# A transformer layer on 8 cores: products for the first maxima in twos, and another order of the sums in the first K and Q tiles

### What is the reference?

```python
q, k, v = split_heads(x @ wq + bq), split_heads(x @ wk + bk), split_heads(x @ wv + bv)
scores = jnp.einsum('bhqd,bhkd->bhqk', q, k) * scaling + adj[:, None, :, :]
ctx = jnp.einsum('bhij,bhjd->bhid', jax.nn.softmax(scores, axis=-1), v)
attn_out = ctx.transpose(0, 2, 1, 3).reshape(b, n, d) @ wo + bo
h = _rmsnorm(x + attn_out, alpha1, gamma1)
ff = jax.nn.silu(h @ w1 + b1) @ w2 + b2
out = _layernorm(x + _rmsnorm(h + ff, alpha2, gamma2))
```

### What does the change do?

The M units that went one in each of the steps -5, -4, -3 and -2 go in twos, in the steps -5 and -3; `units_at` serves all engines, so VectorE's reductions move with them. The lower part of V's weights (`LO_SPLITS`, on VectorE) is made at the end of step -4 and no longer at the end of step -3. In the first K and Q tiles (i = 0, first batch) the nine products of each are grouped differently into the three parts, which alternate between K and Q: K's product of x's lower part of chunk 1 moves from its second part to the head of its third; Q's first part has the upper weights with both parts of x, the lower weights of chunk 0 move to the head of its second part, and the Q tile has no waits for x of its own.

```diff
+M_ALONE = {-M_AHEAD: slice(0, 2), 1 - M_AHEAD: slice(0, 0), 2 - M_AHEAD: slice(2, 4), 3 - M_AHEAD: slice(0, 0)}
+
+
 def units_at(s):
+    if s in M_ALONE:
+        return M_UNITS[M_ALONE[s]]
     return M_UNITS[max(s + M_AHEAD, 0):max(s + M_AHEAD + 1, 0)] + (X_UNITS[s:s + 1] if s >= 0 else [])
...
-        HI_SPLITS, LO_SPLITS = {-8: (3,), -7: (4,), -4: (WV,), WO_HI: (WO,)}, {-8: (3,), -6: (4,), -3: (WV,)}
+        HI_SPLITS, LO_SPLITS = {-8: (3,), -7: (4,), -4: (WV,), WO_HI: (WO,)}, {-8: (3,), -6: (4,), -4: (WV,)}
...
-                    product_by_part(bank[:], by_chunk if (i, b) == (0, 0) else [
+                    k_first = [by_chunk[0], by_chunk[1][:2], by_chunk[1][2:] + by_chunk[2]]
+                    q_first = [[(None, [(wh[:, 0, cols], hi[:, 0, :]), (wh[:, 0, cols], lo[:, 0, :])])],
+                               [(w_lo_there, [(wl[:, 0, cols], hi[:, 0, :])]), (None, [(wh[:, 1, cols], hi[:, 1, :]), (wl[:, 1, cols], hi[:, 1, :])])],
+                               by_chunk[1][2:] + by_chunk[2]]
+                    product_by_part(bank[:], (k_first if kind == "K" else q_first) if (i, b) == (0, 0) else [
```

### Where does the old version spend its time?

The page is one execution under the profiler, slowest core; times in us unless marked ns, Lnnn a source line. Parts: engine busy times, 40 slices in busy tenths (PEclk is TensorE's granted clock), DMA queues, the critical chain, the costliest instruction groups (busy, mean ns, idle before and its releaser), DMA issues.

```text
span 251.4 us, 3706 instructions; the slowest of 8 cores (250.4 to 251.4 us)
## 1 busy us (share of the span) xinstructions
PE 242.7 (97%) x1299; PEld 182.1 (72%) x1299; DVE 186.9 (74%) x410; ACT 122.5 (49%) x235; POOL 73.9 (29%) x95
## 2 busy tenths in 40 slices
PE   8999999999999999999999999999999999999990
PEld 8667746665556664665545788899999888899990
DVE  4498697788768989979995798968576687517554
ACT  4553487536465665748698546641121233331111
POOL 3000364701010046234724430017833420066000
PEclk9999999999999999999999999999999999999997
DMA  5999520041332283222002335484100100000100
GB/s 131 267 266 261 152 38 4 8 134 24 96 104 61 38 195 92 70 65 63 1 4 64 130 100 156 138 173 146 69 31 31 34 33 0 0 3 23 39 31 31
DMA packets 14274, 20.79 MB, mean 83 GB/s; under 512 B 1454, under 2 KB 10160, under 8 KB 14256
## 3 DMA queue, kind: packets, MB, share of 16 engines
q1 hardware_dynamic: 13628, 18.39, 26.6%
q0 software_dynamic: 624, 2.17, 3.7%
q10 hardware_dynamic: 4, 0.00, 0.0%
HBM read 17.38 MB, written 1.57 MB: 75 GB/s over the span
## 4 chain that ended last, share of the span: by engine, by line
PE 90%; DVE 5%; DMA 2%; ACT 1%; issue 1%; SPq 0%; DVEq 0%
PE fill_ps L955 26%; PE score_ps L955 14%; PE score_ps L1047 14%; PE fill_ps L1116 12%; PE ctx_ps L1061 11%; PE ctx_ps L1116 7%; DMA h_rows<-in_L_gnn_wq_dram 2%; PE fill_ps L1018 1%; DVE probs L816 1%; DVE score_ps L806 1%; PE fill_ps L1024 1%; PE fill_ps L1011 1%; PE fill_ps L965 1%; PE score_ps L965 1%; DVE wql L754 0%
## 5 line engine op out<-in xcount | busy, mean ns | idle before, releaser
L668 ACT ACTIVATE probs<-probs 128x512 f32<-128x512 f32 x64 | 38.7, 630 | 28.0 <-DVE probs L816 27.6
L806 DVE CUSTOM_DVE_ANT_0 score_ps<-score_ps,adj_q 128x512 f32<-128x512 f32 x64 | 43.0, 713 | 11.5 <-PE score_ps L1047 11.2
L816 DVE TENSOR_TENSOR probs<-score_ps,adj_k 128x512 f32<-128x512 f32 x64 | 41.1, 684 | 0.7 <-PE score_ps L1047 0.7
L1061 PE MATMUL ctx_ps<-probs,values 128*64 128x512 f32 x128 | 31.1, 606 | 0.0
L1047 PE MATMUL score_ps<-q_parts,k_parts 49*128 49x512 f32 x192 | 28.9, 405 | 0.5 <-DVE probs L816 0.4
L480 POOL TENSOR_TENSOR values<-values,gamma_b 128x384 f32<-128x384 f32 x8 | 8.2, 1020 | 69.5 <-ACT values L634 69.5
L1047 PEld LDWEIGHTS score_ps<-q_parts,k_parts 49*128 49x128 f32 x192 | 16.8, 185 | 6.8 <-DVE probs L816 4.0
L1116 PE MATMUL fill_ps<-w2h,acth 128*128 128x384 f32 x60 | 20.1, 335 | 0.0
L1116 PE MATMUL fill_ps<-w2h,actl 128*128 128x384 f32 x60 | 20.1, 334 | 0.0
L1116 PE MATMUL fill_ps<-w2l,acth 128*128 128x384 f32 x60 | 20.0, 334 | 0.0
L955 PE MATMUL score_ps<-xTh,w1h 128*128 128x512 f32 x48 | 19.0, 396 | 0.0
(11 more groups left out here) (173 smaller groups left out, 532.4 us busy)
## 6 DMA issues: line engine op xcount, KB each, us to landing
raw_ff<-in_L_gnn_w_dram SPq DMA_DIRECT2D x12, 384.0 KB, 3.4
adj_q<-in_adj_dram SPq DMA_DIRECT2D x8, 256.0 KB, 6.1
adj_k<-in_adjT_dram SPq DMA_DIRECT2D x8, 256.0 KB, 8.8
x_in<-in_xT_dram SPq DMA_DIRECT2D x6, 256.0 KB, 9.0
x_res<-in_x_dram POOLq DMA_DIRECT2D x2, 768.0 KB, 6.8
out_dram<-h_rows SPq DMA_DIRECT2D x8, 192.0 KB, 1.9
ctx_rows<-in_x_dram SPq DMA_DIRECT2D x1, 768.0 KB, 9.1
x_res<-in_x_dram SPq DMA_DIRECT2D x1, 768.0 KB, 4.6
```

The costliest lines, as they stand in the source:

```text
L668: act.activation(probs[:, slot, h, :], probs[:, slot, h, :], ACT.Exp).then_inc(exp_done, 1)
L806: dve.tensor_tensor_reduce(out=score_ps[u % 2][h][:], in0=score_ps[u % 2][h][:], in1=adj_q[:, i, :], scale=-1.0, scalar=BIG, op0=ALU.add, ...
L816: dve.tensor_tensor(probs[:, x_no % PROB_SLOTS, h, :], score_ps[u % 2][h][:], adj_k[:, i, :], ALU.add)\
L1061: last = pe.matmul(ctx_ps[HALF * h:HALF * (h + 1), :], values[:, b, kc, HEADS[pair][h], :], probs[:, x_no % PROB_SLOTS, h, :], start=(kc = ...
```

### How long did it take before?

| | |
|---|---|
| time, median of 3 runs | 253.29 us (253.25 to 254.25) |
| profiled execution, its own time | 253.22 us |
| its span on the slowest core | 251.4 us |
| TensorE (PE) busy | 242.7 us, 97% |
| VectorE (DVE) busy | 186.9 us, 74% |
| ScalarE (ACT) busy | 122.5 us, 49% |
| chain that ended last, on PE | 90% of the span |
| granted clock of TensorE, 8 cores | 0.993 to 0.997 |

### Did it help?

Change in run time: +0.92%.

The changed kernel takes 255.44 us (255.09 to 256.75, median of 6 runs), the kernel before 253.25 us beside it: ratio 1.0092, 95% interval 1.0072 to 1.0112. It is 2.2 us slower, where 0.6 us were forecast.

A forecast was written before the change was run, and what follows sets the result against it. TensorE was taken to set the time where the change acts; 1.7 us lost at V1, less 0.7 for the first tiles, less 0.4 for paired units, made 0.6 us slower: 253.9 us, range 253.0 to 254.9.

The forecast's parts named there:

- The wait: TensorE ahead of V1's first part, held by Q1's bank: near 2 us waiting, some 1.7 us later than before.
- the 0.4 us: Maxima's products ahead of the Q1 tile: putting two units in a row saves 0.4 us once.
- The gain of the first tiles: First K and Q tiles: the new order of sums fills TensorE's gap after the first query product, gaining 0.7 us.
- The way to the other side: First tiles gain the full 0.95 us and VectorE's first exponent sums absorb part of the wait: 252.9 us.

The follow-up runs named there:

- the first comparison of the changed kernel: The changed kernel, all parts of the change, measured against the kernel before: 255.44 us beside 253.25 us, ratio 1.0092.
- the second: The changed kernel run again, beside the kernel before and the one with products of zeros in the wait: 256.34 us, ratio 1.0111 to before.

### Why was the prediction wrong?

The direction was right; the size was not: 0.6 us forecast, 2.2 us measured, above the upper end of the range. The main cause of the loss is a wait of 1.9 us of TensorE in a stretch that was full before, ahead of the second V tile (V1), and the fall of TensorE's clock behind it: 1.3 us for the wait, less what the change saves behind the first unit for the maxima, and some 1.4 us more on each core whose clock falls. The prediction gave a loss of over 0.5% a chance of 0.15.

**The wait, right.** The prediction worked out that VectorE would idle for V's upper weights, would then have two units ahead of Q1's lower part, and that V1's first part would start 6.4 us after the read of Q1. In the changed kernel it started 6.41 us after it (25.77 less 19.36), after a wait of 1.90 us where near 2 was forecast. The net of this wait and of the saving by the units in twos was put at 1.7 less 0.4, that is 1.3 us. From the first unit for the maxima to the first for the exponentials the kernel before takes 14.5 us and the changed one 15.8 on every core whose clock stays. The size of the 0.4 us was met partly by luck: a unit alone at 0.43 us and a second one at 0.2 give a saving of 0.2. The two units do take 0.66 us where two single ones took 0.85, which is that 0.2; but the tiles behind them, with no unit between, run closer as well, and from the first unit to the read of Q1 the changed kernel is 0.45 us shorter (5.04 to 5.08 us against 5.49 to 5.54).

**The step that failed: the sum took the wait as lost time alone, with TensorE's clock as before behind it.** The prediction named the 2 us of idle TensorE and gave the products behind them their old durations. On 24 of 48 cores in the first comparison of the changed kernel (six runs of eight cores), and on 33 of 48 in the second, the mean granted clock was 0.990 or less, which no core of the kernel before showed; in the profiled runs these are just the cores whose clock fell behind the wait. There the granted clock of such a core is 0.50 (1.2 GHz) for a little over 3 us, from 0.4 to 1.5 us behind the end of the wait, and the stretch from the first unit for the maxima to the first for the exponentials takes 17.1 to 17.3 us where it takes 15.8 with the clock at 1.00. It is shown by an experiment: with eight products of zeros put into the wait, the wait for VectorE unchanged, the granted clock stayed at 1.00 there on all 16 cores of two profiled runs, none of 160 cores had a mean clock of 0.990 or less, and the time was 254.72 us beside 256.34 for the changed kernel and 253.44 for the kernel before on the same chip. So of the 2.9 us lost there, 1.6 us, the larger part, are the clock's and 1.3 us the wait's, as the net of the change without the fall. How the 2.2 us first measured divide was not taken apart in the same way; half of the cores fell there. On another chip the kernel with the products took 255.34 us beside 253.51 for the kernel before (ratio 1.0058, 1.0024 to 1.0091), though no clock fell; the changed kernel did not run beside it, and single cores ended 1 to 3 us above the rest for reasons that stay open.

**The slowest of eight.** A cost that a core pays with a chance of one half or more was worth more in the time than on the typical core. The median span of all cores rose by 1.1 us from the fall of the clock (252.0 with the products in the wait, 253.1 without), the time by 1.6: in each of the 12 runs of the changed kernel at least three cores had a mean clock of 0.990 or less, and the slowest core was one of them.

The Trainium skill, "TensorE: Matmul & The Clock Gate", section "What's actually happening", says that the window in which the monitor behind the clock looks at the engine's activity is free-running and does not start anew with the kernel. The trace agrees as far as it goes: two cores of one run with waits of 1.90 and 1.89 us behind the same work part ways, one at 0.50 and one at 1.00.

**The gain of the first tiles, too large.** The prediction read 0.7 us from a gap behind the first query product on core 0, the slowest core of the kernel before. With the order of the sums alone changed, the median span of the cores fell by 0.3 us (250.9 to 250.6), and the ratio of the times was 0.9976 (0.9954 to 0.9998), which leaves the size open. The gap differs from core to core: in the kernel before the second query product started 1.02 us after the first on core 0, but 0.31 us after it on core 4 and 0.71 in the median, and with the new order it starts 0.31 to 0.34 us after it everywhere. So the 0.7 us were core 0's alone, and the median core had 0.4 to gain. With 0.3 in place of 0.7 the prediction's own sum gives 1.0 us, against 1.2 us that the median span shows with the clock held up.

**Which part of the change makes the wait.** Neither of its two parts on VectorE alone makes the long one. With units one to a step and V's lower weights early the wait ahead of V1 was 0.21 us and the ratio 1.0005 (0.9967 to 1.0043). With the twos and V's lower weights late, the wait was 1.19 us, ahead of V0's last part, the ratio 1.0042 (1.0009 to 1.0076), and the clock did not fall behind it on any core of the profiled run; of 72 cores three had a mean clock of 0.990 or less, one of them from an earlier stall. Together they make 1.90 us and the fall.

The way to the other side that the prediction gave, 252.9 us with part of the wait absorbed, did not happen: none of the 1.3 us was absorbed up to the first exponentials on any core.

### What carries over to other kernels?

Where a change makes TensorE wait in a stretch that it had filled, price the wait twice: its length, and the products behind it at the lower clock, with the chance that at least one of all cores meets it. Reordering work on a helper engine is judged by the first operation in the new order that has to wait, and by the bank that everything behind it frees. A gap seen on the slowest core is not every core's gap; read the same place on all cores before it is priced.

### What did the runs show of the hardware?

A wait of 1.9 us in otherwise dense work was followed by a fall of the granted clock to 0.50 on 57 of 96 cores of the changed kernel (counted by a mean clock of 0.990 or less), and on the others it was not; with eight products of zeros in it, 128 columns each, it stayed at 1.00 on all 16 cores of two profiled runs. Waits of 1.18 to 1.67 us on the eight cores of another profiled run, with V's lower weights behind the units again, were not followed by a fall. But two shorter waits went ahead of such a fall on one core. In the same profiled run x came late on core 2, and TensorE was idle for 1.06 us and again for 0.44 us among the first tiles. Timeline of TensorE:

```profile
9.46 0.50 PE L960 MATMUL fill_ps<-xTh,wqh 128*128 128x512 f32 x1 [1.06 <-ACT wvh L584]
9.79 0.40 PE L960 MATMUL fill_ps<-xTl,wqh 128*128 128x512 f32 x1
10.63 0.59 PE L960 MATMUL fill_ps<-xTh,wkh 128*128 128x512 f32 x1 [0.44 <-ACT xTh L588]
11.02 0.63 PE L960 MATMUL fill_ps<-xTh,wkl 128*128 128x512 f32 x1
...
14.61 0.40 PE L960 MATMUL fill_ps<-xTh,wqh 128*128 128x512 f32 x1
```

The same core in stretches of 1 us (the granted clock is the first number behind the five engines):

```profile
10.00:11.00 1.00, 0.56 (x2) 0.30 (x2) 0.81 (x6) 0.98 (x2) 0.00 (x0) 0.94 0.97 296
11.00:12.00 1.00, 1.00 (x4) 0.78 (x3) 0.96 (x2) 0.75 (x5) 0.00 (x0) 0.50 0.96 316
12.00:13.00 1.00, 1.00 (x4) 0.80 (x3) 0.06 (x1) 0.83 (x2) 0.00 (x0) 0.50 1.06 328
13.00:14.00 1.00, 1.00 (x3) 0.72 (x3) 1.00 (x5) 0.00 (x0) 0.00 (x0) 0.50 1.00 283
```

A product of 512 columns shows 0.63 us there and 0.40 at the clock of 1.00. This core's first M unit started at 17.46 us, where the other seven had theirs at 13.6 to 14.6, and its span was 254.3 us beside 250.5 to 251.5; how much of this is the late data and how much the clock was not taken apart.
